# A two-level MoE layer on one core: GpSimd's subtraction without its waits for VectorE's low parts

### Which function is being tuned?

```python
def _gemma_mlp(x, gate_w, up_w, down_w):
    g = jnp.einsum('bsh,hi->bsi', x, gate_w)
    u = jnp.einsum('bsh,hi->bsi', x, up_w)
    return jnp.einsum('bsi,ih->bsh', jax.nn.gelu(g, approximate=True) * u, down_w)

rw = softmax(router_logits); w, sel = top_k(rw, 2); w = w / w.sum(-1, keepdims=True)
dense_w = zeros((B, E)).at[arange(B)[:, None], sel].add(w)
out = sum over e of dense_w[:, e] * _gemma_mlp(x, skill_gate[e], skill_up[e], skill_down[e])
out = out + _gemma_mlp(x, shared_gate, shared_up, shared_down)
return x + out
```

### What does the change do?

Two conditional waits are removed from GpSimd's loop. One was for VectorE's low part of x, the other for its low part of a piece of the expert weights. GpSimd still waits for the high part of its own hidden tile. TensorE's own waits on the same two semaphores stay.

```diff
             for t in range(STEPS):
                 pool.wait_ge(hi_ok, t + 1)
-
-                if t in X_AT:
-                    pool.wait_ge(x_lo_ok, list(X_AT).index(t) + 1)
-                if t in PIECES:
-                    pool.wait_ge(sk_lo_ok, PIECES[t] + 1)
                 nc.gpsimd.tensor_tensor(hidden_lo(t), hidden_full(t), hidden_hi(t), ALU.subtract).then_inc(lo_ok, 1)
```

### What does the profiler show before the change?

The page is one execution under the profiler, slowest core; times in us unless marked ns, Lnnn a source line. Parts: engine busy times, 40 slices in busy tenths (PEclk is TensorE's granted clock), DMA queues, the critical chain, the costliest instruction groups (busy, mean ns, idle before and its releaser), DMA issues.

```text
span 224.4 us, 7185 instructions
## 1 busy us (share of the span) xinstructions
PE 214.0 (95%) x2739; PEld 167.7 (75%) x2740; DVE 124.9 (56%) x224; ACT 136.3 (61%) x221; POOL 112.4 (50%) x113
## 2 busy tenths in 40 slices
PE   7884998999999999999999999999999999999995
PEld 3441454545444458899999999999999999999995
DVE  4594899486879997553443444434434434334341
ACT  5256775757887978665565564565554655655550
POOL 3042445444554566755545546456455465465552
PEclk9998899999999999999999999999999999999999
DMA  6999400000000000000010010010010010010011
GB/s 201 395 435 421 187 1 0 3 0 1 0 3 0 0 1 3 3 3 1 3 50 3 3 50 3 3 50 3 1 50 3 3 50 3 4 50 3 0 50 50
DMA packets 2671, 11.73 MB, mean 52 GB/s; under 512 B 336, under 2 KB 592, under 8 KB 2128
## 3 DMA queue, kind: packets, MB, share of 16 engines
q1 hardware_dynamic: 2496, 11.01, 12.3%
q10 hardware_dynamic: 144, 0.26, 0.5%
HBM read 9.18 MB, written 2.10 MB: 50 GB/s over the span
## 4 chain that ended last, share of the span: by engine, by line
PE 89%; DVE 1%; issue 0%; DVEq 0%
PE g_ps L565 9%; PE o_ps L583 7%; PE u_ps L565 7%; PE o_ps L585 6%; PE g_ps L567 6%; PE u_ps L567 6%; PE o_ps L584 6%; PE u_ps L566 6%; PE g_ps L566 6%; PE o_ps L546 3%; PE o_ps L548 3%; PE o_ps L547 3%; PE g_ps L533 3%; PE u_ps L535 3%; PE u_ps L533 3%; PE g_ps L535 3%
## 5 line engine op out<-in xcount | busy, mean ns | idle before, releaser
L242 POOL TENSOR_TENSOR h<-h 128x512 f16<-128x512 f32 x96 | 110.7, 1159 | 107.0 <-ACT h L274 69.9
L398 DVE SCALAR_TENSOR_TENSOR h<-gel,sk_factor,u_ps 128x512 f32<-128x512 f32 x64 | 47.8, 747 | 75.0 <-ACT gel L269 72.3
L269 ACT ACTIVATE gel<-g_ps,sk_gate 128x512 f32<-128x512 f32 x64 | 44.0, 687 | 56.6 <-PE g_ps L567 56.6
L274 ACT CAST h<-h 128x512 f16<-128x512 f32 x96 | 58.5, 609 | 1.7 <-DVE h L398 1.7
L565 PE MATMUL g_ps<-x,wsk 128*128 128x128 f16 x256 | 46.6, 221 | 0.4
L565 PE MATMUL u_ps<-x,wsk 128*128 128x128 f16 x256 | 46.3, 219 | 0.0
L567 PE MATMUL u_ps<-x,wsk 128*128 128x128 f16 x256 | 46.2, 219 | 0.0
L566 PE MATMUL g_ps<-x,wsk 128*128 128x128 f16 x256 | 46.2, 219 | 0.0
L566 PE MATMUL u_ps<-x,wsk 128*128 128x128 f16 x256 | 46.2, 219 | 0.0
L567 PE MATMUL g_ps<-x,wsk 128*128 128x128 f16 x256 | 46.2, 219 | 0.0
L585 PE MATMUL o_ps<-h,wsk 128*128 128x128 f16 x256 | 45.9, 219 | 0.0
(11 more groups left out here) (96 smaller groups left out, 307.6 us busy)
## 6 DMA issues: line engine op xcount, KB each, us to landing
wsk<-skills SPq DMA_DIRECT2D x3, 2048.0 KB, 17.2
outT<-xT SPq DMA_DIRECT2D x7, 256.0 KB, 2.0
xT<-xT SPq DMA_DIRECT2D x1, 1024.0 KB, 8.5
wsh<-shared SPq DMA_DIRECT2D x3, 256.0 KB, 3.7
xT<-xT SPq DMA_DIRECT2D x1, 768.0 KB, 6.5
xT<-xT ACTq DMA_DIRECT2D x1, 256.0 KB, 3.3
outT<-xT SPq DMA_DIRECT2D x1, 192.0 KB, 2.4
outT<-xT SPq DMA_DIRECT2D x1, 64.0 KB, 1.6
```

The source lines that it names most:

```text
L242: nc.gpsimd.tensor_tensor(hidden_lo(t), hidden_full(t), hidden_hi(t), ALU.subtract).then_inc(lo_ok, 1)
L269: nc.scalar.activation(gel[:, t % NG, :], g_ps[t % 2][:, :], ACT.Gelu_apprx_tanh, scale=scale).then_inc(gelu_ok, 1)
L274: nc.scalar.copy(hidden_hi(t), hidden_full(t)).then_inc(hi_ok, 1)
L398: nc.vector.scalar_tensor_tensor(out=h32[:, t % N32, :], in0=gel[:, t % NG, :], scalar=factor, in1=u_ps[t % 2][:, :], op0=ALU.mult, op1=AL ...
```

### What were the times without the change?

| | before |
|---|---|
| time, median of 3 runs | 226.04 us (225.59 to 226.26) |
| the profiled execution | 226.19 us, span 224.4 us |
| TensorE, matmuls | 214.0 us busy, 95% of the span |
| VectorE | 124.9 us, 56% |
| ScalarE | 136.3 us, 61% |
| GpSimd | 112.4 us, 50% |
| mean granted TensorE clock | 0.992 |

### Did it help?

Slower: a run takes 1.2% more time than it did.

The changed kernel takes 228.60 us (median of 5 runs, 228.15 to 228.79) against 225.84 us for the kernel before in the same comparison. The ratio is 1.0117, 95% interval 1.0101 to 1.0133: it is slower by 2.6 us by the ratio and by 2.8 us by the medians. The profiled execution took 228.6 us, with a span of 226.8 us.

A forecast was written before the change was run, and what follows sets the result against it. The prediction took TensorE to bound the kernel and summed 0.5 (first low part) + 0.5 + 0.6 (two masked diagonals) + 0.3 (full VectorE) = 1.9 us, forecasting 227.9 us, range 226.2 to 230.0.

The forecast's parts named there:

- TensorE bounds the kernel and gains nothing from an earlier subtraction: TensorE is busy 95% of the span; hidden low parts are used six steps later, so starting them earlier brings nothing.
- the cast and the hidden tile both follow the same gelu: Without the wait, GpSimd's subtraction starts just as VectorE's low part of the same step does.
- GpSimd slows VectorE when both of VectorE's inputs lie in SBUF: VectorE's low part beside a GpSimd subtraction: 1.27 us instead of 0.74 us, 0.53 us more for 0.73 us of overlap.
- the first low part costs 0.53 us in full: TensorE waits 3.01 us for the first low part of x, so the added 0.53 us is paid in full.
- way to no loss: Later, TensorE's two buffers hide longer low parts; the first subtraction mostly misses the first: 226.1 us; within 0.3%, chance 0.20.
- the masked diagonal near 37 us costs 0.5 us: TensorE waits for a masked diagonal that VectorE makes behind low parts; counted as 0.5 us more.
- the diagonal at 60 us costs 0.6 us: Another masked diagonal behind low parts, counted as 0.6 us; weight pieces, 1.28 us alone, would grow by up to 0.8 us.
- VectorE's full stretch from 65 to 75 us costs 0.3 us more: Where VectorE is full, at 65 to 75 us, the longer low parts were counted as 0.3 us more.

### Why was the prediction right in its direction, and which terms were off?

The main cause of the measured outcome: without the waits GpSimd's subtraction gets ahead of VectorE's low part, and VectorE's low part, which reads two tiles in SBUF, is held until the subtraction ends. In the changed kernel 17 of the 20 low parts start 0.1 to 0.7 us behind a subtraction that is still running; in the kernel before only 7 of 20 start beside a running one. Three stretches pass that on to TensorE: the first low part of x (its wait grew from 3.01 to 3.80 us), the other low parts of x, and the weight piece ahead of the last masked diagonal (wait from 0.37 to 1.22 us). The masked diagonal is a product in PSUM that VectorE multiplies by the identity, in order behind its low parts, and that TensorE needs next. The changed kernel took 228.60 us against 225.84 us, ratio 1.0117 (1.0101 to 1.0133). With nine of the twenty waits put back, the eight for x and the one ahead of that diagonal, it took 226.02 us against 226.09 us, ratio 1.0001 (0.9973 to 1.0029).

- That TensorE bounds the kernel and gains nothing from an earlier subtraction: held. TensorE is busy for 95% of the span in both profiles, and no wait of it for GpSimd's low part of the hidden tile is listed in either.
- That the cast and the hidden tile both follow the same gelu, so that subtraction and low part start together: held. In the changed kernel they start at 17.99 and 18.16 us, and at 60.47 and 60.58 us.
- That GpSimd slows VectorE when both of VectorE's inputs lie in SBUF: the pair of engines and the condition held, the kind of effect did not. It is not a slower rate but a hold to the end of the subtraction: the 128x512 low part ended 0.54 us after it (19.69 against 19.15 us; before the change, 32.07 against 31.53 us), the 128x1024 piece 1.07 us after it (62.70 against 61.63 us), and all 17 held low parts of the changed kernel keep to these two figures within 0.01 us, wherever in the subtraction they began. VectorE's product of gelu and u, which reads one tile in SBUF and one in PSUM, took 0.73 us at 62.83 us although a subtraction was running when it began. With a memset of 0.96 us on GpSimd instead, covering the whole low part, it took 0.74 us as alone. By the Trainium skill, SBUF — State Buffer, Who interferes with whom, a VectorE instruction with two SBUF inputs contends with a GpSimd instruction that reads SBUF and not with one that only writes it, and whichever comes second is fully blocked. These runs agree in both parts.
- That the first low part costs 0.53 us in full: the step was mis-sized. The 0.53 us came from one case in which VectorE had started 0.43 us behind GpSimd. Now it starts 0.17 us behind, so nearly all of the subtraction is waited for: 1.53 us instead of 0.74 us, 0.79 us more. The way to no loss by which the first subtraction would start too late to matter did not come about. With the wait of that step alone put back, the ratio fell from 1.0117 to 1.0072, about 1.0 us.
- That the masked diagonal near 37 us costs 0.5 us: the size is about right, the place is not fixed. In the two profiles its wait is 1.47 us against 0.77 us, but not all of that is low parts: in the profiled execution a tiny VectorE operation at 27.98 us was held too, 1.07 us instead of 0.23 us. With the first wait alone put back, TensorE waited 0.68 us for this diagonal, less than in the kernel before, and 1.12 us for the one near 25 us instead. With all eight waits for x put back instead of the first alone, the stretch from the first product with x to the diagonal near 37 us fell from 17.66 to 17.06 us, 0.6 us; the ratio went from 1.0072 to 1.0045, also 0.6 us, with overlapping intervals, and the medians differ by 0.3 us.
- That the diagonal at 60 us costs 0.6 us: too little. It is 1.22 - 0.37 = 0.85 us, the whole growth of the piece ahead of it (2.12 against 1.28 us), for which the prediction itself had allowed up to 0.8 us. With that one wait put back as well, the ratio went from 1.0045 to 1.0001, 1.0 us.
- That VectorE's full stretch from 65 to 75 us costs 0.3 us more: wrong. From the last masked diagonal to the end both kernels take 163.8 us. VectorE's busy time from 65 to 95 us rose from 25.7 to 28.2 of 30 us, which still fits, and TensorE was busy for 30.00 us of it in both. The way to no loss that the prediction named, TensorE's two buffers hiding longer low parts, is borne out in this later stage as far as the outcome goes, and for the first three pieces too: with eight waits for x and that of the fourth piece put back, these three still took 2.12 us, and from the diagonal near 37 us to the last one it was 23.77 us, as in the kernel before.
- The clock was not in the prediction's sum, and most of the loss is there without it. The granted clock is at 0.50 (1.2 GHz) from about 18.3 to 25.2 us in the profile after, against about 21.1 to 24.5 us before. With 16 matmuls of zeros in TensorE's idle time the clock stayed at 1.0 in both kernels, and they took 227.93 and 225.12 us: 2.81 us apart by the medians (2.4 us by the ratios), against 2.76 us (2.6 us) without them. The intervals of the ratios leave room for up to about 1 us of clock in the loss. By the Trainium skill, TensorE: Matmul & The Clock Gate, HAM oscillation, a long idle gap of TensorE makes the work behind it start at the lower clock. The traces agree in part: the clock fell during this idle gap in the changed kernel, but 1.1 us behind it in the kernel before, so that the first products there still ran at the full clock.

The sum is 0.79 us (first low part) + 0.3 to 0.6 us (other low parts of x) + 0.85 us (last diagonal) = 1.9 to 2.2 us, against 1.9 us predicted and 2.6 to 2.8 us measured. That the predicted sum comes near it is partly luck: its 0.3 us for the full stretch was nothing, while the first low part and the last diagonal were each about 0.25 us too small. The rest is 0.4 to 0.9 us. The clock may be in it: in the two profiles TensorE's matmuls between the first product with x and the diagonal near 37 us take 16.9 us in the changed kernel against 15.8 us, 1.0 us more for the same work, with the clock low for longer. The spread of the runs may be in it too: the kernel before alone ran from 224.40 to 227.39 us in 29 runs.

What stays open: how much of the loss is the clock, and how the 0.3 to 0.6 us of the steps 3 to 9 divides over seven low parts and the tiny operations between them. With nine waits put back, the ratio's interval would leave room for up to 0.6 us from the other eleven pieces; the equal 163.8 us behind the last diagonal speaks against it for the eight that lie there, and the equal 23.77 us ahead of it for the other three.

### What carries over to other kernels?

A wait that looks superfluous by its data can be what keeps two engines from holding each other up; look at the lengths of both engines' instructions where they would newly overlap, and size the cost by how far the other operation still has to run, not by a share of the overlap. Then ask which of the longer instructions has TensorE waiting right behind it: here nine of twenty waits carried all of the loss, and the other eleven could be left out without a measurable change. A clock that is low for longer in one profile is sized only once both kernels have been run with it held, and with enough runs to tell some tenths of a microsecond apart.

### What did the runs show of the hardware that was not expected?

The hold has a constant end. Whether VectorE began 0.17 or 0.73 us behind the subtraction, its 128x512 low part ended 0.54 to 0.55 us after it, and its 128x1024 piece 1.07 to 1.08 us after it: in each case about 0.2 us less than the operation's own length alone (0.74 and 1.28 us).

A tiny operation is held as well. In the changed kernel, a tensor_scalar of 128x4 elements beside a subtraction:

```profile
27.87 1.16 POOL L237 TENSOR_TENSOR h<-h 128x512 f16<-128x512 f32 x1 [1.55 <-ACT h L269]
...
27.98 1.07 DVE L355 TENSOR_SCALAR sh_gate<-i_bits 128x4 f32<-128x4 f32 x1
```

Its other length, in the kernel with the wait of step 2 put back, where the subtraction began only at 27.28 us:

```profile
27.07 0.23 DVE L357 TENSOR_SCALAR sh_gate<-i_bits 128x4 f32<-128x4 f32 x1
```

It has only one tile as an input besides its scalar, so having two tiles in SBUF as inputs is not the only condition. The Trainium skill, SBUF — State Buffer, Who interferes with whom, counts tensor_scalar among the operations that can take the shared port pair in a faster mode; the row agrees. With one element per partition it was not held. The same operation in the kernel before, on four elements and on one, each begun while a subtraction was running (25.85 to 27.01 us and 38.56 to 39.72 us):

```profile
26.34 0.70 DVE L323 TENSOR_SCALAR e_bits<-n_all 128x4 uint32<-128x4 uint32 x1
```
```profile
38.65 0.15 DVE L323 TENSOR_SCALAR e_bits<-n_all 128x1 uint32<-128x1 uint32 x1
```

The hold also goes the other way: of two subtractions in a row at 60.47 and 62.41 us the second, which started 0.29 us before the piece ended, took 1.32 us instead of 1.16 us.
